# DLRM tower: MLP steps at every fourth round, two buffers of z, and four rounds a tile summed without an add of halves

**Profiler page.** The page is one execution under the profiler, slowest core; times in us unless marked ns, Lnnn a source line. Parts: engine busy times, 40 slices in busy tenths (PEclk is TensorE's granted clock), DMA queues, the critical chain, the costliest instruction groups (busy, mean ns, idle before and its releaser), DMA issues.

```text
span 941.7 us, 10279 instructions
## 1 busy us (share of the span) xinstructions
PE 790.0 (84%) x3816; PEld 286.0 (30%) x3816; DVE 595.2 (63%) x512; ACT 195.9 (21%) x333; POOL 587.3 (62%) x609
## 2 busy tenths in 40 slices
PE   0444858988697899999698799999698799999999
PEld 0111313332232233333232233333233233333333
DVE  0043548967496566778587467679498366679970
ACT  1221212121131222211131222221122123120002
POOL 6756666687577467677577466677677566761100
PEclk9967979999799899999799899999799899999999
DMA  4414349988697577889799387889699368878850
GB/s 155 154 40 92 88 90 216 223 190 198 143 226 176 110 169 175 179 190 202 156 218 209 83 179 172 175 189 212 153 210 232 89 154 173 183 162 163 167 102 1
DMA packets 40329, 150.65 MB, mean 160 GB/s; under 512 B 11284, under 2 KB 11668, under 8 KB 28248
## 3 DMA queue, kind: packets, MB, share of 16 engines
q0 software_dynamic: 29776, 114.33, 60.8%
q1 hardware_dynamic: 10504, 35.67, 10.6%
HBM read 52.43 MB, written 0.01 MB: 56 GB/s over the span
## 4 chain that ended last, share of the span: by engine, by line
PE 54%; POOL 18%; issue 11%; another core or an unknown queue 7%; DMA 6%; DVE 4%; ACT 0%; POOLq 0%; DVEq 0%
PE main_ps L334 30%; POOL emb L235 16%; PE z_ps L359 12%; PE x_ps L390 8%; DMA prod<-prod 6%; DVE prod L423 4%; PE main_ps L390 2%; POOL prod L247 2%; PE x_ps L314 2%; PE main_ps L335 1%; DMA idx<-in_ids 0%; ACT y_sb L479 0%; DVEq L412 0%; POOLq L232 0%
## 5 line engine op out<-in xcount | busy, mean ns | idle before, releaser
L423 DVE TENSOR_TENSOR prod<-main_ps,quad_t 128x1024 f32<-128x1024 f32 x448 | 523.5, 1218 | 199.7 <-PE main_ps L335 131.6
L235 POOL DMA_INDIRECT emb<-in_tbl,idx x512 | 495.6, 968 | 201.7 <-issue 149.7
L334 PE MATMUL main_ps<-e_t,w_sb 64*128 64x512 f32 x1024 | 500.7, 626 | 93.2 <-ACT e_t L446 39.7
L335 PE MATMUL main_ps<-e_t,w_sb 64*128 64x512 f32 x1024 | 500.7, 626 | 0.0
L334 PEld LDWEIGHTS main_ps<-e_t,w_sb 64*128 64x128 f32 x1024 | 185.3, 193 | 360.1 <-issue 220.9
L359 PE MATMUL z_ps<-prod,const_sb 128*32 128x512 f32 x1304 | 171.5, 620 | 22.0 <-DMA prod<-prod 9.6
L335 PEld LDWEIGHTS main_ps<-e_t,w_sb 64*128 64x128 f32 x1024 | 185.3, 193 | 0.0
L247 POOL DMA_DIRECT2D prod<-prod x93 | 91.6, 989 | 111.1 <-DVE prod L423 104.5
L423 DVE TENSOR_TENSOR prod<-main_ps,e_t 128x1024 f32<-128x1024 f32 x64 | 78.1, 1220 | 118.0 <-PE main_ps L335 45.8
L457 ACT ACTIVATE quad_t<-x_ps 32x512 f32<-32x512 f32 x224 | 131.2, 586 | 2.6
L446 ACT ACTIVATE e_t<-x_ps 128x512 f32<-128x512 f32 x64 | 38.2, 597 | 437.0 <-PE x_ps L314 224.8
(11 more groups left out here) (11 smaller groups left out, 24.2 us busy)
## 6 DMA issues: line engine op xcount, KB each, us to landing
prod<-prod POOLq DMA_DIRECT2D x93, 1024.0 KB
w_sb<-in_w SPq DMA_DIRECT2D x65, 512.0 KB
emb<-in_tbl,idx POOLq DMA_INDIRECT x512
w_sb<-in_w SPq DMA_DIRECT2D x1, 1024.0 KB
z_sb<-in_ctx SPq DMA_DIRECT2D x64, 2.0 KB
idx<-in_ids SPq DMA_DIRECT2D x1, 192.0 KB
const_sb<-in_const SPq DMA_DIRECT2D x1, 125.0 KB, 2.1
idx<-in_ids SPq DMA_DIRECT2D x1, 64.0 KB, 1.9
```

The source lines that it names most:

```text
L235: pool.indirect_dma_start(out=emb[:, n % G_SLOTS, s, odd * EMBED:(odd + 1) * EMBED], out_offset=None, in_=tables[f], in_offset=bass.Indire ...
L334: nc.tensor.matmul(main_ps[:, slot, :], w_sb[LOW, u % W_SLOTS, :], even[LOW, 0, :], start=True, stop=True)
L335: nc.tensor.matmul(main_ps[:, slot + 1, :], w_sb[UP, u % W_SLOTS, :], odd[UP, 0, :], start=True, stop=True)\
L423: nc.vector.tensor_tensor(prod[:, s:s + 2, :], main_ps[:, slot:slot + 2, :], e_q, ALU.mult)\
```

**Old kernel.**

- median of 3 runs: 943.93 us (942.79 to 948.96)
- the profiled execution: its own time, its span: 943.53 us, 941.7 us
- TensorE busy, weight loads beside it: 790.0 us (84%), 286.0 us
- VectorE, ScalarE, GpSimd busy: 595.2 us (63%), 195.9 us (21%), 587.3 us (62%)
- chain of waits: PE 54%, POOL 18%, issue 11%, unknown queue 7%, DMA 6%, DVE 4%
- DMA: 150.65 MB, mean 160 GB/s; queue of GpSimd 114.33 MB, 60.8% of 16 engines

**Computes.**

```python
BATCH, FIELDS, EMBED = 2048, 32, 64            # ids: (2048, 32), tables: 32 x (rows, 64), w: (496, 64, 64)
e = jnp.stack([tbl_f[ids[:, f]] for f in range(32)], axis=1)      # gather: (2048, 32, 64), float32
p, q = e[:, ids_x, :], e[:, ids_y, :]                             # the 496 pairs i < j
z = jnp.einsum('bpj,bpj->bp', jnp.einsum('bpi,pij->bpj', p, w), q)
h = jnp.concatenate([z, dense_ctx], axis=1)                       # (2048, 512)
h = jnp.maximum(h @ W_top1 + b_top1, 0.0)                         # 512 -> 512
h = jnp.maximum(h @ W_top2 + b_top2, 0.0)                         # 512 -> 256
y = h @ W_top3                                                    # 256 -> 1
```

**Patch.** The steps of the MLP move from rounds 4, 6, ... 16 to rounds 6, 10, ... 30 of the next tile. z_sb gets a second buffer, taken by the tile's parity, and the copy of a tile's first z waits for the MLP of two tiles before. Rounds 9, 17, 25 and 29 of tiles 0 to 2 are no longer folded by a DMA and are summed with 8 matmuls; all four were folded before. The folds thus go from 93 to 81. A branch for folds by VectorE, whose list was empty, is deleted.

```diff
--- before.py
+++ after.py
@@ -72,14 +72,13 @@
 P_SLOTS = 16
 PAST = 3
 LAG = 4
-
-UNFOLDED = [(TILES - 1, ROUNDS - k) for k in range(1, PAST + 1)]
 E_SLOTS = 8
 Q_SLOTS = 8
 G_SLOTS = 6
 FULL = [r for r in range(ROUNDS) if all(PIECES[2 * r + h][0] == "low" for h in range(2))]
-DMA_FOLDS = FULL
-DVE_FOLDS = []
+
+
+FOLDS = [(t, r) for t in range(TILES) for r in FULL if (t == TILES - 1 or r not in (9, 17, 25, 29)) and (t < TILES - 1 or r < ROUNDS - 3)]
 POOL_GATHERS = 4
 
 
@@ -110,7 +109,7 @@
 CTX_ROWS = [[(z % P, W1_ROWS[z] - PAIRS) for z in range(kt * P, kt * P + P) if W1_ROWS[z] >= PAIRS] for kt in range(KTILES)]
 
 DUO_ROUNDS = (-9, -7, -5, -3, -1, 1, 3, 5, 7, 9, 11, 13, 15, 17, 19, 21)
-MLP_ROUNDS = (4, 6, 8, 10, 12, 14, 16)
+MLP_ROUNDS = (6, 10, 14, 18, 22, 26, 30)
 
 
 def order_events():
@@ -171,7 +170,7 @@
         w_sb = sb("w_sb", [P, W_SLOTS, P])
         prod = sb("prod", [P, 2 * P_SLOTS, TILE])
         y_sb = sb("y_sb", [1, TILE])
-        z_sb = sb("z_sb", [P, KTILES, TILE])
+        z_sb = sb("z_sb", [P, 2, KTILES, TILE])
         h1 = sb("h1", [P, HID1 // P, TILE])
         h2 = sb("h2", [P, HID2 // P, TILE])
         w1_sb = sb("w1_sb", [P, KTILES, HID1])
@@ -195,7 +194,6 @@
         evicted = sem("evicted")
         mains = sem("mains")
         products = sem("products")
-        folded = sem("folded")
         dma_folded = [sem(f"dma_folded{k}") for k in range(4)]
         reduced = sem("reduced")
         z_out = sem("z_out")
@@ -239,7 +237,7 @@
                 ).then_inc(gathered[n % G_SLOTS], 16)
 
             def fold(t, r):
-                n = len(DMA_FOLDS) * t + DMA_FOLDS.index(r)
+                n = FOLDS.index((t, r))
                 s = 2 * ((NUNIT * t + ROUND * r) % P_SLOTS)
 
                 pool.wait_ge(products, NUNIT * t + ROUND * (r + 1))
@@ -257,7 +255,7 @@
                     room = len([g for g in todo if g[0] < seen + ahead(g[0])])
                     for _ in range(min(room, POOL_GATHERS) if paced else room):
                         gather(*todo.pop(0))
-                    if n // ROUND in DMA_FOLDS and (t, n // ROUND) not in UNFOLDED:
+                    if (t, n // ROUND) in FOLDS:
                         fold(t, n // ROUND)
                     elif paced:
 
@@ -295,7 +293,7 @@
 
                         sp.wait_ge(z_out, KTILES * t + n + 1)
                     for row, f in CTX_ROWS[n]:
-                        sp.dma_start(z_sb[row:row + 1, n, :], ctx_t[f:f + 1, t * TILE:(t + 1) * TILE]).then_inc(ctx_in, 16)
+                        sp.dma_start(z_sb[row:row + 1, t % 2, n, :], ctx_t[f:f + 1, t * TILE:(t + 1) * TILE]).then_inc(ctx_in, 16)
                 elif kind == "mlp" and n == MLP_STEPS - 1:
                     sp.wait_ge(evicted, EVICTED["mlp", t, n])
                     sp.dma_start(out[:, t * TILE:(t + 1) * TILE], y_sb[:, :]).then_inc(y_out, 16)
@@ -340,11 +338,9 @@
                 if r % ROUNDS_KT == 0 and KTILES * t + kt > 0:
                     pe.wait_ge(z_out, KTILES * t + kt)
                 pe.wait_ge(products, NUNIT * t + ROUND * (r + 1))
-                whole = (t, r) in UNFOLDED or r not in DVE_FOLDS + DMA_FOLDS
-                if not whole and r in DVE_FOLDS:
-                    pe.wait_ge(folded, len(DVE_FOLDS) * t + DVE_FOLDS.index(r) + 1)
-                if not whole and r in DMA_FOLDS:
-                    n = len(DMA_FOLDS) * t + DMA_FOLDS.index(r)
+                whole = (t, r) not in FOLDS
+                if not whole:
+                    n = FOLDS.index((t, r))
                     pe.wait_ge(dma_folded[n % 4], 16 * (n // 4 + 1))
                 rr = r % ROUNDS_KT
                 for p in range(ROUND if whole else 2):
@@ -371,7 +367,7 @@
                 if t == TILES - 1:
                     pe.wait_ge(products, NUNIT * TILES)
                 if n < HID1 // P:
-                    w, x, m = w1_sb, z_sb, n
+                    w, x, m = w1_sb, z_sb[:, t % 2], n
                 elif n < MLP_STEPS - 1:
                     w, x, m = w2_sb, h1, n - HID1 // P
                 else:
@@ -422,17 +418,6 @@
                     slot, s = 2 * (n % MAIN), 2 * (n % P_SLOTS)
                     nc.vector.tensor_tensor(prod[:, s:s + 2, :], main_ps[:, slot:slot + 2, :], e_q, ALU.mult)\
                       .then_inc(products, 1)
-                    if u % ROUND == 1 and n >= ROUND and (u // ROUND - 1) % ROUNDS in DVE_FOLDS:
-
-                        dve.wait_ge(products, n - 1)
-                        s = 2 * ((n - ROUND - 1) % P_SLOTS)
-                        low, high = prod[:, s:s + ROUND, :], prod[:, s + ROUND:s + 2 * ROUND, :]
-                        nc.vector.tensor_tensor(low, low, high, ALU.add).then_inc(folded, 1)
-            if ROUNDS - 1 in DVE_FOLDS:
-                dve.wait_ge(products, NUNIT * TILES)
-                s = 2 * ((NUNIT * TILES - ROUND) % P_SLOTS)
-                low, high = prod[:, s:s + ROUND, :], prod[:, s + ROUND:s + 2 * ROUND, :]
-                nc.vector.tensor_tensor(low, low, high, ALU.add).then_inc(folded, 1)
 
         @block.scalar
         def _(act):
@@ -459,9 +444,10 @@
 
             def z_tile(t, kt):
                 act.wait_ge(reduced, ROUNDS * t + ROUNDS_KT * (kt + 1))
-                if kt == 0 and t > 0:
-                    act.wait_ge(mlp_ps, MLP_STEPS * (t - 1) + HID1 // P)
-                nc.scalar.activation(z_sb[:, kt, :], z_ps[:, :], ACT.Copy).then_inc(z_out, 1)
+                if kt == 0 and t > 1:
+
+                    act.wait_ge(mlp_ps, MLP_STEPS * (t - 2) + HID1 // P)
+                nc.scalar.activation(z_sb[:, t % 2, kt, :], z_ps[:, :], ACT.Copy).then_inc(z_out, 1)
 
             def mlp(t, n):
                 if t == 0 and n == 0:
```

**Outcome.** New time over old: 0.9949, so faster.

| | before | after |
|---|---|---|
| median, 42 runs each on the same chip | 944.37 us (934.5 to 950.89) | 940.36 us (931.11 to 952.31) |
| ratio of after to before | | 0.9949 (95% interval 0.9931 to 0.9966) |
| the profiled execution: its own time, its span | 943.53 us, 941.7 us | 949.51 us, 947.7 us |
| TensorE, GpSimd busy | 790.0, 587.3 us | 814.7, 573.6 us |
| DMA moved, mean | 150.65 MB, 160 GB/s | 138.07 MB, 146 GB/s |

The kernel became 0.5% faster, 4 us by the medians and 5 us by the ratio, where 34 us were forecast.

The account below looks back on a forecast made before the run. Per tile, TensorE was to bind while MLP steps run and the DMA queue at the seam of two tiles. From 944 us, minus 32 at two seams, minus 4 at tile 0, plus 2 in the last tile: 910 us, range 896 to 930.

Parts of the forecast that it names:

- What TensorE alone needs for a tile: Steady tile without other limits: 32 rounds at 5.2 us, MLP steps and four whole sums, 194 us, 21 less than now.
- the fast phase: Part of a tile without MLP steps: VectorE makes 21 units in 25 us, DMA share 1.01; should mostly vanish.
- the seam: Where two tiles meet; there the DMA queue was said to bind, with folds and gathers landing late.
- the 21 us by which the steady tile of 215 exceeds 194: Time per tile above TensorE's own need, taken as transfer backlog at the seam; three quarters expected back.
- Three quarters of 21 us at each of two seams, 32 us: Expected gain of 16 us at each of the two tile boundaries that the MLP reaches, 32 us together.
- Fewer folds as a gain of 4 us at the end of tile 0: Tile 0 has no MLP and keeps its fast phase; fewer folds may give 4 us at its seam.
- The last tile, 2 us slower: No seam behind it, VectorE and TensorE nearly even there; MLP steps moved late were to cost 2 us.
- The strongest way to the other side: Backlog comes from GpSimd's queue order, nothing won, twelve whole sums at 0.93 us added: 955 us; slower given 0.03.

**Why the prediction was wrong.**

**The main cause.** Call the distance from one tile's first MLP step to the next tile's a steady tile. In the kernel before it lost time to two things, and the prediction saw one of them. The larger one is that TensorE's signals of completion come late while GpSimd's indirect gathers go on, up to 8.4 us after the record of the work has ended; it costs the kernel about 55 us in all, before the change and after it alike. The smaller one is a backlog of the fold transfers. With the gathers of tiles 1 to 3 replaced by plain transfers of the same size, the kernel before goes to a ratio of 0.9419 of its time (889.2 beside 943.2 us) and the changed kernel from 0.9949 to 0.9361 (871.0 beside 930.2 us): 5.8% and 5.9%. All ratios here are to the kernel before on the same chip, since chips differ. The change did not touch that, and the rest was small.

**What TensorE alone needs for a tile: right, 3 us too high.** The prediction said 194 us, from the distance of the MLP steps; with plain transfers both steady tiles of the changed kernel are 191.3 us, and TensorE's recorded waits there are nil.

**That the fast phase between the MLP and the seam vanishes and the transfers are spread: right.** In the windows that the prediction was read from the DMA share stays under 0.9 where it was 1.01, and VectorE's 14, 21 and 11 units in 25 us became 16 or 17.

**That the 21 us by which the steady tile of 215 exceeds 194 are this backlog: wrong, and this step failed.** It was put as "folds and gathers land late", from a DMA share of 1.01 next to a window of 11 units and a clock of 0.85. Two things that stand side by side were read as cause and effect. The run that issued no fold at all had the DMA engines at 0.1 to 0.2 and took 993 us, with steady tiles of 228 and 225 us. With plain transfers the tile of the kernel before is 198 us, so of its 215 us some 17 went with the late signals; 7 more go when the folds no longer land late. The trace of before held the hint: at 451.29 us VectorE begins an operation, and the next one begins at 461.32 after 8.80 us of waiting for "remote", in a kernel on one core that has nothing remote.

**Three quarters of 21 us at each of two seams, 32 us: mis-sized by the same step.** Free of the delays the change brings 7 us a seam (198.2 to 191.3 us), so the backlog is a third of what the sum took it for. As a whole the change is then worth between 5 us (0.6%, by the ratios 0.9361 and 0.9419, each with an interval of half a per cent to either side) and 17 us (by the spans of 871.2 and 888.1 us, of two chips); on one chip, the spread with all folds kept took 882.8 us beside 889.2, both with plain transfers. With the delays 0.5% are left.

**Fewer folds as a gain of 4 us at the end of tile 0: not seen.** With plain transfers in tiles 1 to 3, tile 0 (from VectorE's first operation of it to the first of tile 1) takes 240.9 us in the kernel before and 241.6 in the changed one. Over the whole kernel, unfolding alone has a ratio of 0.9994; the spread alone has 0.9883 and the full change 0.9949, so the unfolded rounds cost some 6 us in the presence of the gathers, though with the intervals all but touching. With plain transfers they shorten the steady tile by 1 us and the span from 880.5 to 871.2 us, on two chips. In the profiles the late signals cost 11 us a tile with the spread and 24 folds, 24 us with the full change and 20 folds (in an execution 9 us slower than the median), and 35 us if no fold is issued (227 us as against 191.3); the full change with transposes that read other data shows 13 us in its fastest execution, so the 24 are a rough figure. Why the delays grow as GpSimd issues fewer folds among its gathers is not shown.

**The last tile, 2 us slower: the number came out, the reason is not borne out.** From VectorE's first operation of the tile to its last it was 198.9 us and is 201.8, in one profiled execution each, and the gathers still run in most of it. With plain transfers it goes the other way, from 189.0 to 185.8 us. So MLP steps that move late do not by themselves cost the 2 us.

**The strongest way to the other side** was that the backlog comes from the order of gathers and folds in GpSimd's queue and not from the pace, so that nothing is won and the whole sums come on top, 955 us. It was right that little is won (940.4 us) and it named GpSimd's stream as the suspect, but by way of transfers that land late. With the transposes reading other data, so that TensorE waits for no gather, the ratio is 0.9966: late landing isn't it.

**What to carry to other kernels.**

A dip of the pace next to a busy transfer queue is not yet caused by it: before a backlog enters a sum, take one of the waits in the dip and ask what ended it, and if the profile says "remote" or "unknown queue" on a single core, leave that time out of the gain or put a wide range around it. The time that an engine alone needs for a stage can be forecast well from evenly spaced marks in the chain (194 forecast, 191.3 reached); how much of the rest a change gets back has to be shown by taking the suspected cause away. Where indirect gathers run beside dense matmuls, measure once what the same bytes cost as plain transfers: here that was worth 6% of the kernel, some ten times what the tuning of the schedule gave. It is a measurement and no remedy, since the plain transfers fetch other rows than the kernel needs.

**What the runs showed of the hardware.**

**Indirect gathers of GpSimd delay TensorE's signals of completion.** With them a semaphore of TensorE rises up to 8.4 us after the record of its work has ended in the kernel before (452.90 and 461.29 us), and VectorE waits up to 8.80 us; with plain transfers of the same size all come within 0.05 us between 300 and 840 us, no such wait is left there, and the two steady tiles of the changed kernel agree to 0.01 us. In a spell the signals also come at an even pace: VectorE's operations in the kernel before start at 447.00, 448.44, 449.86 and 451.29 us, 1.43 us apart, where their own duration is 1.23, and the late semaphores of the sum, the transposes and the unit behind it rise at 458.43, 459.86 and 461.29 us, again 1.43 us apart. What sets that step was not found.

**The granted clock of TensorE falls behind such a spell, not ahead of it.** Windows of the kernel before (columns: us, then busy us and instructions of TensorE, its weight loads, VectorE, ScalarE, GpSimd, then TensorE clock, DMA share, GB/s):

```profile
451.00:454.00 3.00, 3.00 (x18) 1.49 (x16) 1.31 (x2) 0.00 (x0) 2.21 (x3) 1.00 0.58 219
454.00:457.00 3.00, 0.63 (x4) 0.00 (x0) 0.00 (x0) 0.00 (x0) 2.57 (x3) 1.00 0.31 66
457.00:460.00 3.00, 0.00 (x0) 0.00 (x0) 0.00 (x0) 0.12 (x1) 2.35 (x3) 0.58 1.11 218
460.00:463.00 3.00, 0.40 (x2) 0.41 (x4) 1.44 (x2) 2.72 (x5) 0.94 (x1) 0.50 0.65 134
```

VectorE has nothing to do from 452.5 us on; TensorE, out of room, stops at 454.6; and only then does the clock go from 1.00 to 0.50, from 2.4 to 1.2 GHz. So this delay is no effect of the clock, and the lower clock is a second cost of it. The Trainium skill, "TensorE: Matmul & The Clock Gate", Part 1, says that the lower level is the default and that activity lifts it; this trace agrees, with 0.63 us and then none of 3 us busy ahead of the fall. With plain transfers in tiles 1 to 3 the clock shows no fall after the first tile: it is 1.00 in every stretch from 250 to 871 us.
